# Pairwise-interaction tower, last chunk: the order of first-layer products, pair products and packing changed for tiles 11 to 15

## The chip, the cores and the metric

The kernel runs on one core of one Trainium2 chip. The metric is device microseconds of one execution, the median of several runs. A core has a matrix engine (TensorE, PE in the profile; its weight loads are PEld), a vector engine (VectorE, DVE), an activation engine (ScalarE, ACT), a general engine (GpSimd, POOL) and a queue engine (SyncE, SP). All five run their own instruction lists in order and wait for each other by semaphores. SP, ACT and POOL can also issue DMAs.

## What is computed

For each of 2048 samples, 50 embedding rows of 16 numbers are looked up. All 1225 inner products of two different rows are formed, 16 dense numbers are appended, and a network with three layers gives one number:

```
e = jnp.stack([tbl_0[ids[:, 0]], ..., tbl_49[ids[:, 49]]], axis=1)
z = einsum('bid,bjd->bij', e, e)[:, i < j]
h = concatenate([z, dense_ctx], axis=1)
h = maximum(h @ W_top1 + b_top1, 0.0)      # 1241 x 512
h = maximum(h @ W_top2 + b_top2, 0.0)      # 512 x 256
y = h @ W_top3                             # 256 x 1
```

## The kernel before

The samples are cut into 16 tiles (T = 0 to 15) of 128, four tiles to a chunk. Small tables are looked up by products with one-hot matrices a chunk ahead; rows of the big tables come by one indirect DMA per tile and table from POOL (`gathers`, L448, 19 per tile). Everything below concerns the last chunk, tiles 12 to 15 (FINAL = 12, LAST = 15), and the end of tiles 10 and 11, where no lookups are left and the order of each engine's work is written out by hand at the end of its block.

A tile passes through these steps:

1. Rows. DVE splits the gathered rows into a high and a low f16 part (`split_rows`, L576 to L589) and transposes them (`turn`, L604). For tile 15 this is done in two parts (`last_rows`, L620 to L636).
2. Pair products ("dots"). PE forms the inner products in eight halves of 16 small products each (`half_dots`, L841, 32 rows by 100 columns). Half h waits until both copies of half h-2 are done.
3. Copies. ACT copies one side of each half from PSUM to SBUF (`copy_half`, L1018), DVE the other side (`copy_half`, L644). The tile has two sides, a = 0 and 1.
4. Packing. DMAs move the copied products into the layout that the first layer wants: nine pieces for each of the two sides, 18 DMAs (`pack`, issued by SP, L383). For tile 15 alone, SP issues six, ACT six (L1096) and POOL six (L472). A wait in `pack` keeps it from starting before all copies of the tile are done.
5. Splitting the products. ACT writes the high half in f16 (`split_products`, L1077, semaphore z_hi), after the packing has landed; DVE writes the low half (L552, semaphore z_split). For tile 15 both go in two parts (`split_last`, L1087 and L561).
6. First layer. 33 products of 512 columns into `hid_ps`: for each of 11 slabs k, high half times high weight, high half times low weight, low half times high weight. `first_part` (by way of `first_layer`, L881) runs them slab by slab and waits for z_split. `high_part` (L902) runs the 22 with the high half and waits only for z_hi; `low_part` (L909) runs the other 11 after z_split. Tile 15 has its own bank and does them at the head of `last_mlp` (L854, L858).
7. The rest of the network (`mlp`): ACT (or DVE for tile 14, `activate`, L649) applies the relu; PE turns the result (TURN_STEP, L933); ACT or DVE copies it (L1106, L655); PE does the second layer (L2_STEP, L938); DVE adds the bias and does the third layer (`score`, L704 and L706).

The order of PE in the last chunk, before: dots of 13; the 33 products of 11; turn 11; 6 products of 12; second layer 11; 27 products of 12; dots of 14; turn and second layer of 12; 33 products of 13; turn and second layer of 13; dots of 15 with two high products of 14 after each half from the third on; the other high products, the low products, turn and second layer of 14; `last_mlp` for tile 15.

ACT, before: copies of 13, split of 12, relu and copy of 11, relu of 12, copies of 14, copy of 12, split of 13, relu and copy of 13, split of 14, copies of 15, its six packing DMAs for 15, split of 15. The split of tile T is also held until its packing, which SP issues in the order of the tiles.

Of the kernel before, what the change touches and what calls it, by code (L numbers as in the profile page):

```python
# [75 lines left out]
ST = 11  # L76
TOP = 5
PIECES = []
# [11 lines left out]
KP = DENSE_P + DENSE_R  # L90
# [65 lines left out]
LAST = NTILES - 1  # L156
FINAL = (NCH - 1) * TPC
LAST_KS = (range(0, 6), range(6, ST))
LAST_J = (JS + JM, JS + JM + 5, JJ)
LAST_FIELDS = 2 * (LAST_J[1] - LAST_J[0]) - 1  # L160
HALVES = 2 * EVACS
FILL_FROM, FILL = 2, 2
# [9 lines left out]
TURN_STEP, L2_STEP = 5, 7  # L172
L1_MM = ST * 3
ONE_K = ST - 1
L1_BETWEEN = 6

LAG = 3
# [7 lines left out]
def build(nc, small, med, big, ids_small, ids_med, ids_sample, ids_big, dense, w1, w2, b2, w3, y):  # L185
    ctx = ExitStack()
    with ctx:
# [11 lines left out]
        w1_sb = sb("w1_sb", [128, ST, 2, HID1], F16)  # L199
# [52 lines left out]
        hid_last = gram_ps[:, 0, :]  # L252
# [92 lines left out]
        def _(sp):  # L345
# [20 lines left out]
            def pack(T, sides=range(TWO), pieces=PIECES):  # L366
# [13 lines left out]
                for a in sides:  # L380
                    for piece in pieces:
                        out, src = piece_of(piece, T, a)
                        sp.dma_start(out, src).then_inc(packed[T % 2], 16)  # L383
# [91 lines left out]
        def _(dve):  # L475
# [284 lines left out]
            split_rows(LAST - 1)  # L760
            turn(LAST - 1)
            for h in range(HALVES):
                copy_half(LAST - 1, h)
            split_products(LAST - 2)
            last_rows(0)
            score(LAST - 3)
            last_rows(1)
# [13 lines left out]
        def _(pe):  # L781
# [44 lines left out]
            def half_dots(T, h):  # L826
# [18 lines left out]
                last.then_inc(half_done, 1)  # L845

            def last_mlp():

                T = LAST
                for i, ks in enumerate(LAST_KS):  # L850
                    pe.wait_ge(z_hi, T + 1 + i)
                    for k in ks:
                        for w in range(2):
                            nc.tensor.matmul(hid_last, z_parts[0:KP, T % 2, 0, k, :], w1_sb[0:KP, k, w, :],  # L854
                                             start=(k == 0 and w == 0), stop=False)
                    pe.wait_ge(z_split, T + 1 + i)
                    for k in ks:
                        last = nc.tensor.matmul(hid_last, z_parts[0:KP, T % 2, 1, k, :], w1_sb[0:KP, k, 0, :],  # L858
                                                start=False, stop=(k == ST - 1))
                last.then_inc(mlp_done, 1)  # L860
                pe.wait_ge(scored, T)
# [108 lines left out]
            for h in range(HALVES):  # L970
                half_dots(FINAL + 1, h)
            first_part(FINAL - 1, 0, L1_MM)
            mlp(FINAL - 1, TURN_STEP)
            first_part(FINAL, 0, L1_BETWEEN)
            mlp(FINAL - 1, L2_STEP)
            first_part(FINAL, L1_BETWEEN, L1_MM)
            for h in range(HALVES):
                half_dots(LAST - 1, h)
            mlp(FINAL, TURN_STEP)
            mlp(FINAL, L2_STEP)  # L980
            first_part(LAST - 2, 0, L1_MM)
            mlp(LAST - 2, TURN_STEP)
            mlp(LAST - 2, L2_STEP)
            fill = 0
            for h in range(HALVES):
                half_dots(LAST, h)
                if h >= FILL_FROM:
                    high_part(LAST - 1, fill, fill + FILL)
                    fill += FILL
            high_part(LAST - 1, fill, 2 * ST)  # L990
            low_part(LAST - 1)
            mlp(LAST - 1, TURN_STEP)
            mlp(LAST - 1, L2_STEP)
            last_mlp()
            pe.wait_ge(scored, NTILES)
# [3 lines left out]
        def _(act):  # L999
# [178 lines left out]
            copy_mlp(FINAL - 1, TURN_STEP + 1)  # L1178
            copy_mlp(FINAL, FEED - 1)
            for h in range(HALVES):  # L1180
                copy_half(LAST - 1, h)
            copy_mlp(FINAL, TURN_STEP + 1)
            split_products(LAST - 2)
            copy_mlp(LAST - 2, FEED - 1)
# [81 lines left out]
```

## Time and profile before

| | |
|---|---|
| median of three runs | 451.74 us (450.16 to 453.58) |
| the profiled execution | 453.39 us |
| its span, first to last instruction | 451.3 us, so 2.1 us lie around it |
| mean granted TensorE clock | 0.89 of 2.4 GHz |
| PE busy | 342.9 us, 76% |
| POOL busy | 322.7 us, 71% |
| DVE busy | 295.8 us, 66% |
| ACT busy | 198.8 us, 44% |

The profile shows one execution. The span is counted from its first instruction; all positions in this text are microseconds from there. The end time of a TensorE product is modelled, and a few records can be missing, so a stretch is better read from the start of one group to the start of the next. The busy shares are averages over the whole span; the change touches only what happens after about 372 us.

### The profile page before, as it was taken

What the parts mean: (1) busy time and instruction counts of PE and PEld (TensorE: products, weight loads), DVE (VectorE), ACT (ScalarE), POOL (GpSimd) and SP (SyncE); (2) the same over time, 40 slices, a digit from 0 to 9 for tenths busy, and PEclk for the clock granted to TensorE, in tenths of its full rate; (3) what the DMA queues carried; (4) which work ended last, traced back from release to release, by engine and by line L of the source; (5) the groups of instructions that cost most, each with busy time, mean ns of one, the idle gap of its engine ahead of it and who ended that gap; (6) DMA issues with size and microseconds to landing.
All of it is one profiled execution on the core that took longest, in us unless ns stands there. A gap on an engine that the chain in (4) does not pass through costs nothing.

```text
span 451.3 us, 13158 instructions
## 1 busy us (share of the span) xinstructions
PE 342.9 (76%) x5633; PEld 247.4 (55%) x5633; DVE 295.8 (66%) x606; ACT 198.8 (44%) x288; POOL 322.7 (71%) x318
## 2 busy tenths in 40 slices
PE   0568167566488979979989699798895948989886
PEld 0567067565366657666666476656653525454543
DVE  2599899999357579758576687566715437165551
ACT  2335712246235774455457653445487324140511
POOL 5788777777777777787777777778777777776020
PEclk9978659978679997989999969699998895988999
DMA  6994503423321344243213433111121222212020
GB/s 161 407 367 142 173 7 101 118 77 86 82 44 39 104 115 94 63 136 88 47 32 103 115 95 65 36 43 36 40 53 24 66 50 50 48 15 61 5 61 1
DMA packets 24638, 38.92 MB, mean 86 GB/s; under 512 B 8532, under 2 KB 15876, under 8 KB 24452
## 3 DMA queue, kind: packets, MB, share of 16 engines
q1 hardware_dynamic: 14166, 35.04, 24.0%
q0 software_dynamic: 9920, 2.55, 6.6%
q8 instruction: 44, 0.72, 0.7%
q10 hardware_dynamic: 494, 0.49, 0.3%
q14 instruction: 14, 0.11, 0.1%
HBM read 26.98 MB, written 0.14 MB: 60 GB/s over the span
## 4 chain that ended last, share of the span: by engine, by line
PE 34%; DVE 18%; ACT 13%; SPq 11%; issue 10%; DMA 8%; POOL 5%; another core or an unknown queue 0%; DVEq 0%; ACTq 0%; POOLq 0%
PE hid_ps L881 12%; SPq L383 11%; DVE onehot L490 9%; PE look_ps L803 8%; ACT gram L1010 6%; POOL emb L448 5%; DMA ids_bc<-ids_dram 5%; PE mid_ps L938 5%; PE gram_ps L820 3%; ACT z_both L1077 2%; DVE turned L604 2%; PE gram_ps L841 2%; ACT looked L1047 2%; DMA z_both<-gram 2%; DVE w_sb L672 1%
## 5 line engine op out<-in xcount | busy, mean ns | idle before, releaser
L448 POOL DMA_INDIRECT emb<-tbl,gidx x304 | 318.9, 1049 | 95.7 <-issue 88.4
L881 PE MATMUL hid_ps<-w_sb,z_both 127*128 127x512 f16 x462 | 112.3, 386 | 0.0
L803 PE MATMUL look_ps<-parts,onehot 125*128 125x64 f16 x1836 | 75.0, 203 | 44.5 <-DVE onehot L490 29.9
L490 DVE TENSOR_SCALAR onehot<-ids_bc,rows 125x2048 f16<-125x2048 f16 (+1 forms) x144 | 92.2, 690 | 19.2 <-PE look_ps L803 14.7
L803 PEld LDWEIGHTS look_ps<-parts,onehot 125*128 125x128 f16 x1836 | 69.5, 105 | 56.2 <-issue 20.8
L1010 ACT ACTIVATE gram<-gram_ps 50x784 f32<-50x784 f32 x96 | 78.2, 815 | 29.6 <-PE gram_ps L820 26.7
L803 PE MATMUL look_ps<-parts_med,onehot 125*128 125x128 f16 x800 | 57.1, 233 | 14.4 <-DVE onehot L490 13.8
L881 PEld LDWEIGHTS hid_ps<-w_sb,z_both 127*128 127x128 f16 x462 | 41.5, 99 | 46.1 <-issue 3.3
L803 PEld LDWEIGHTS look_ps<-parts_med,onehot 125*128 125x128 f16 x800 | 53.1, 105 | 20.6 <-DVE parts_med L663 13.9
L490 DVE TENSOR_SCALAR onehot<-ids_bc,rows_med 125x1024 f16<-125x1024 f16 x100 | 45.8, 495 | 28.2 <-PE look_ps L803 24.4
L1047 ACT ACTIVATE looked<-look_ps 128x1024 f16<-128x1024 f32 (+1 forms) x28 | 26.7, 954 | 67.0 <-PE look_ps L803 66.6
L820 PE MATMUL gram_ps<-turned 32*128 32x100 f16 x1536 | 28.6, 216 | 25.4 <-ACT gram L1010 23.1
L604 DVE STREAM_TRANSPOSE turned<-split 128x800 uint32<-128x800 uint32 x30 | 46.6, 1625 | 0.5
L938 PE MATMUL mid_ps<-w_sb,h_turned 128*128 128x256 f32 x120 | 37.8, 469 | 2.8 <-ACT h_turned L1106 2.1
L820 PEld LDWEIGHTS gram_ps<-turned 32*128 32x128 f16 x1536 | 20.8, 99 | 31.3 <-ACT gram L1010 25.9
L552 DVE SCALAR_TENSOR_TENSOR z_both<-z_both 127x704 f16<-127x704 f32 x30 | 25.3, 884 | 12.3 <-ACT z_both L1077 12.3
L1102 ACT ACTIVATE h<-hid_ps 128x512 f32<-128x512 f32 x14 | 8.4, 597 | 56.4 <-PE hid_ps L881 51.8
L938 PEld LDWEIGHTS mid_ps<-w_sb,h_turned 128*128 128x128 f32 x120 | 27.2, 238 | 8.5 <-ACT h_turned L1106 2.9
L1077 ACT ACTIVATE z_both<-z_both 127x1408 f16<-127x1408 f32 x15 | 20.6, 1371 | 11.1 <-DMA z_both<-gram 11.1
L644 DVE TENSOR_SCALAR gram<-gram_ps 50x392 f32<-50x392 f32 x32 | 17.4, 568 | 11.7 <-PE gram_ps L841 11.6
L1018 ACT ACTIVATE gram<-gram_ps 50x392 f32<-50x392 f32 x32 | 15.3, 490 | 21.4 <-PE gram_ps L841 21.2
L841 PE MATMUL gram_ps<-turned 32*128 32x100 f16 x512 | 17.4, 223 | 8.8 <-DVE turned L604 5.2
(74 smaller groups left out, 221.7 us busy)
## 6 DMA issues: line engine op xcount, KB each, us to landing
ids_bc<-ids_dram SPq DMA_DIRECT2D x28, 512.0 KB
emb<-tbl,gidx POOLq DMA_INDIRECT x304
z_both<-gram SPq DMA_DIRECT2D x31, 121.0 KB
z_both<-w SPq DMA_DIRECT2D x1, 2816.0 KB
z_both<-gram SPq DMA_DIRECT2D x31, 90.8 KB
z_both<-gram SPq DMA_DIRECT2D x152, 6.2 KB
z_both<-gram SPq DMA_DIRECT2D x31, 60.5 KB
gram<-small SPq DMA_DIRECT2D x2, 512.0 KB, 5.1
```

The lines of the kernel that those rows point to most:

```text
L383: sp.dma_start(out, src).then_inc(packed[T % 2], 16)
L448: pool.indirect_dma_start(emb[:, T % TPC, f, :], None, big[f], bass.IndirectOffsetOnAxis(ap=gidx[:, T, f:f + 1], axis=0)).then_inc(landed, 16)
L490: nc.vector.tensor_scalar(onehot[0:TP, s % RING, 0:cnt, :], ids_bc[0:TP, o % IDS_BUFS, 0:cnt, :], row, None, ALU.is_equal).then_inc(onehot ...
L604: nc.vector.transpose(out, src[:, :, w0:w0 + WORDS]).then_inc(turned_ready, 1)
L803: last = nc.tensor.matmul(bank[:, half, at:at + width], onehot[0:TP, at_ring, i, t * TILE:(t + 1) * TILE], moving.rearrange("p i s d -> p ...
L820: last = nc.tensor.matmul(gram_ps[:, r, i * TWO * NF:(i + 1) * TWO * NF], turned[p, T % 2, b:b + TWO, :].rearrange("p a m -> p (a m)"), bu ...
L841: last = nc.tensor.matmul(gram_ps[:, r, i * TWO * NF:(i + 1) * TWO * NF], turned[p, T % 2, b:b + TWO, :].rearrange("p a m -> p (a m)"), bu ...
L881: return nc.tensor.matmul(hid_ps[:, :], z_parts[0:KP, T % 2, x, k, :], w1_sb[0:KP, k, w, :], start=(i == 0), stop=(i == L1_MM - 1))
L938: last = nc.tensor.matmul(out_ps, h1_turned[:, n, :], w2_sb[:, n, :], start=(n == 0), stop=(n == N1 - 1))
L1010: nc.scalar.activation(out, src, ACT.Copy, scale=1.0 / (SCALE * SCALE)).then_inc(gram_copied, 1)
L1047: nc.scalar.activation(out, src, ACT.Copy).then_inc(looked_ready, 1)
L1077: nc.scalar.activation(halves(T, 0), products(T), ACT.Copy, scale=ZSCALE).then_inc(z_hi, 1)
```

## The change

It does five things. (1) The high products of tile 11 are placed between the dots of tile 13, two after each half from the third on; tiles 11, 12 and 13 run all high products before the low ones. (2) Turn and second layer of tile 12 move ahead of the dots of tile 14, and the high products of tile 13 go between those dots, two after each half. So the split of tile 13 by ACT moves ahead of ACT's copies of tile 14, and DVE's `score` of tile 12 moves ahead of DVE's copies of tile 14. (3) Tile 14 is packed by two queues: SP issues all nine pieces of side 0 and three of side 1, ACT the other six of side 1, right after its copies. (4) Between the dots of tile 15 stands one high product of tile 14 instead of two. (5) The first part of tile 15's first layer moves ahead of the second layer of tile 14.

```diff
+SP_PIECES, ACT_PIECES = PIECES[:3], PIECES[3:]
...
                 for a in sides:
-                    for piece in pieces:
+                    for piece in (SP_PIECES if T == LAST - 1 and a == 1 else pieces):
...
             turn(LAST - 1)
+            score(LAST - 3)
             for h in range(HALVES):
                 copy_half(LAST - 1, h)
             split_products(LAST - 2)
             last_rows(0)
-            score(LAST - 3)
             last_rows(1)
...
+            def last_layer(i):
+                T = LAST
+                ks = LAST_KS[i]
+                pe.wait_ge(z_hi, T + 1 + i)
+                for k in ks:
+                    for w in range(2):
+                        nc.tensor.matmul(hid_last, z_parts[0:KP, T % 2, 0, k, :], w1_sb[0:KP, k, w, :],
+                                         start=(k == 0 and w == 0), stop=False)
+                pe.wait_ge(z_split, T + 1 + i)
+                for k in ks:
+                    last = nc.tensor.matmul(hid_last, z_parts[0:KP, T % 2, 1, k, :], w1_sb[0:KP, k, 0, :],
+                                            start=False, stop=(k == ST - 1))
+                if i == len(LAST_KS) - 1:
+                    last.then_inc(mlp_done, 1)
             def last_mlp():
-                for i, ks in enumerate(LAST_KS):
-                    pe.wait_ge(z_hi, T + 1 + i)
...
-                last.then_inc(mlp_done, 1)
...
             for h in range(HALVES):
                 half_dots(FINAL + 1, h)
-            first_part(FINAL - 1, 0, L1_MM)
+                if h >= FILL_FROM:
+                    high_part(FINAL - 1, FILL * (h - FILL_FROM), FILL * (h - FILL_FROM + 1))
+            high_part(FINAL - 1, FILL * (HALVES - FILL_FROM), 2 * ST)
+            low_part(FINAL - 1)
             mlp(FINAL - 1, TURN_STEP)
-            first_part(FINAL, 0, L1_BETWEEN)
+            high_part(FINAL, 0, L1_BETWEEN)
             mlp(FINAL - 1, L2_STEP)
-            first_part(FINAL, L1_BETWEEN, L1_MM)
+            high_part(FINAL, L1_BETWEEN, 2 * ST)
+            low_part(FINAL)
+            mlp(FINAL, TURN_STEP)
+            mlp(FINAL, L2_STEP)
             for h in range(HALVES):
                 half_dots(LAST - 1, h)
-            mlp(FINAL, TURN_STEP)
-            mlp(FINAL, L2_STEP)
-            first_part(LAST - 2, 0, L1_MM)
+                high_part(LAST - 2, FILL * h, FILL * (h + 1))
+            high_part(LAST - 2, FILL * HALVES, 2 * ST)
+            low_part(LAST - 2)
             mlp(LAST - 2, TURN_STEP)
             mlp(LAST - 2, L2_STEP)
-            fill = 0
             for h in range(HALVES):
                 half_dots(LAST, h)
                 if h >= FILL_FROM:
-                    high_part(LAST - 1, fill, fill + FILL)
-                    fill += FILL
-            high_part(LAST - 1, fill, 2 * ST)
+                    high_part(LAST - 1, h - FILL_FROM, h - FILL_FROM + 1)
+            high_part(LAST - 1, HALVES - FILL_FROM, 2 * ST)
             low_part(LAST - 1)
             mlp(LAST - 1, TURN_STEP)
+            last_layer(0)
             mlp(LAST - 1, L2_STEP)
+            last_layer(1)
             last_mlp()
...
             copy_mlp(FINAL, FEED - 1)
+            copy_mlp(FINAL, TURN_STEP + 1)
+            split_products(LAST - 2)
             for h in range(HALVES):
                 copy_half(LAST - 1, h)
-            copy_mlp(FINAL, TURN_STEP + 1)
-            split_products(LAST - 2)
+            pack(LAST - 1, ACT_PIECES)
             copy_mlp(LAST - 2, FEED - 1)
```

FILL and FILL_FROM are 2, HALVES is 8, ST is 11, L1_BETWEEN is 6.

## Rows read from the trace of the kernel before

**Rows 1.** Chain of waits, tiles 11 to 13: start us, us, what, instructions.

```profile
379.68 8.94 PE hid_ps L881 x33
...
393.04 5.83 PE hid_ps L881 x27
...
405.50 3.78 PE mid_ps L938 x8
409.28 7.75 PE hid_ps L881 x33
```

**Rows 2.** Timeline of PE: dots of 13, turn of 13, third half of 15.

```profile
374.98 1.33 PE L841 MATMUL gram_ps<-turned 32*128 32x100 f16 x32 [1.05 <-DVE gram L644]
376.58 1.33 PE L841 MATMUL gram_ps<-turned 32*128 32x100 f16 x32 [0.28 <-ACT gram L1018]
378.35 1.33 PE L841 MATMUL gram_ps<-turned 32*128 32x100 f16 x32 [0.43 <-DVE gram L644]
...
417.80 0.63 PE L933 MATMUL mid_ps<-identity,h 128*128 128x128 f32 x4 [0.78 <-ACT h L1102]
...
422.40 0.53 PE L841 MATMUL gram_ps<-turned 32*128 32x100 f16 x16 [0.63 <-DVE gram L644]
```

**Rows 3.** Table by windows: length, busy PE, PEld, DVE, ACT, POOL, then PEclk, DMA.

```profile
354.00:356.00 2.00, 2.00 (x46) 0.99 (x42) 0.74 (x2) 0.66 (x2) 1.51 (x2) 1.00 0.11 18
...
372.80:373.20 0.40, 0.40 (x16) 0.40 (x20) 0.40 (x1) 0.00 (x0) 0.40 (x1) 0.56 0.39 89
...
382.80:383.20 0.40, 0.40 (x2) 0.14 (x1) 0.40 (x1) 0.00 (x0) 0.40 (x1) 0.64 0.52 148
...
403.20:403.60 0.40, 0.40 (x19) 0.38 (x16) 0.31 (x1) 0.31 (x1) 0.10 (x1) 0.96 0.01 1
...
410.00:410.40 0.40, 0.40 (x3) 0.12 (x2) 0.40 (x2) 0.00 (x0) 0.35 (x1) 0.51 0.00 0
```

**Rows 4.** Timeline of SP: the packing issues of tiles 13 and 14.

```profile
380.37 14.10 SPq L383 DMA_DIRECT2D z_both<-gram  x18
...
404.46 13.44 SPq L383 DMA_DIRECT2D z_both<-gram  x18
```

**Rows 5.** Timeline of ACT: split of 14, packing and split of 15.

```profile
419.08 1.38 ACT L1077 ACTIVATE z_both<-z_both 127x1408 f16<-127x1408 f32 x1
...
428.63 5.60 ACTq L1096 DMA_DIRECT2D z_both<-gram  x6
435.49 1.47 ACT L1087 ACTIVATE z_both<-z_both 127x768 f16<-127x768 f32 x2 [7.05 <-DMA z_both<-gram]
```

**Rows 6.** Timeline of DVE: end of rows of 15; its last copy of 15, low split of 14.

```profile
418.21 0.76 DVE L636 STREAM_TRANSPOSE turned<-split 128x160 uint32<-128x160 uint32 x2
...
427.95 0.57 DVE L644 TENSOR_SCALAR gram<-gram_ps 50x392 f32<-50x392 f32 x1 [0.43 <-PE gram_ps L841]
428.56 1.69 DVE L552 SCALAR_TENSOR_TENSOR z_both<-z_both 127x704 f16<-127x704 f32 x2
```

**Rows 7.** Chain of waits, from the dots of tile 15 to its first layer.

```profile
425.46 0.46 PE gram_ps L841 x16
425.92 0.54 PE hid_ps L902 x2
...
430.61 2.39 PE hid_ps L909 x11
...
433.86 0.64 PE mid_ps L933 x4
...
435.27 1.99 PE mid_ps L938 x8
437.26 2.59 PE gram_ps L854 x12
439.86 1.29 PE gram_ps L858 x6
...
443.31 1.09 PE gram_ps L858 x5
```

More of the change, by code:

```diff
@@ L845, in half_dots @@
                 last.then_inc(half_done, 1)
+            def last_layer(i):
[12 more added lines that the diff above has]
+                    last.then_inc(mlp_done, 1)
             def last_mlp():
                 T = LAST
-                for i, ks in enumerate(LAST_KS):
-                    pe.wait_ge(z_hi, T + 1 + i)
[L852 to L859, printed above, removed]
-                last.then_inc(mlp_done, 1)
                 pe.wait_ge(scored, T)
```

## Prediction, made before the changed kernel had run

> **What bounds the kernel now.** I read the page first and left its shares alone: the change acts only after 372 us, so the stretch decides. I then followed the chain of waits from there to the end. It lies almost wholly on PE, and shows three things: tile 11's 33 products, tile 12's 27, tile 13's 33, each in one block [rows 1]. I then asked the timeline of PE for the holes beside them: between the dots of tile 13 PE waits 1.05, 0.28 and 0.43 us for copies, and 0.78 us for a relu before a turn [rows 2]. The table by windows shows the granted clock, which has the two levels 1.2 and 2.4 GHz (0.50 and 1.00): full at 354 us, falling near 373.0 after PE stood idle for the rows of tile 13, back at about 383.1 in the block of tile 11's products, falling again at 403.6 after the dots of tile 14 had run alone, back at 410.4 [rows 3]. Last I read SP, ACT and DVE for what becomes late when PE is quicker. SP packs 13 from 380.37 and 14 from 404.46 [rows 4]; the split of 14 follows at 419.08, in time for the dots of 15 [rows 5]. The rows of tile 15 are there at 418.97 [rows 6]; no order of PE can start those dots sooner. They start at 421.11, so PE has 2.1 us to win there and no more.
>
> **Prices.** A first-layer product at full clock takes 5.83/27 = 0.216 us [rows 1]; at the low level twice that, 0.43 (8 at 0.43 and 25 at 0.216 give 8.84 of the 8.94 us of the first row of rows 1). A half of dots with two products costs 0.46 + 0.54 = 1.00 us at full clock [rows 7]; at the low level 1.33/2 + 0.86, about 1.5 us [rows 2]. A packing issue takes 13.44/18 = 0.747 us on SP [rows 4] and 5.60/6 = 0.93 us on ACT [rows 5]; landing and the start of the split come 419.08 - 417.90 = 1.2 us after the last issue [rows 4, 5].
>
> **The change, part by part.**
>
> *Dots of 13 with products of 11.* The first wait of 1.05 us stays (DVE is still at the low split of 11). The waits of 0.28 and 0.43 us go, filled by products. But twelve products at 0.43 us now stand before the last half. The third half starts at 374.98 as before, five steps of 1.5 us follow, and the last half takes 0.65: dots end at 383.1 instead of 379.68, copies 0.6 later at 383.7 instead of 380.3. What remains is 2 + 10 + 11 = 23 products. How long they take hangs on the clock. The trace has one level for dots mixed with two products, full, but it was full when that stretch began [rows 3]; a return from the low level inside such a mixture it does not show. In the old order it returned 3.5 us after the products had begun to run alone [rows 1, 3]. Bounds: it returns within the mixture at about 379.7, or only 3.5 us after the dots, at 386.6. I take the second, the nearer row, since both returns in rows 3 fall in unbroken blocks. Then 8 products take 3.4 us and 15 take 3.2: the block ends at 389.75, 1.1 us later than 388.62. With the early return it ends at 387.1, 1.5 us sooner.
>
> *Tile 12.* Turn 11, second layer and tile 12's products cost 398.87 - 388.62 = 10.25 us as before; high before low changes no count, and z_hi and z_split of 12 are long there. End 400.0. Now turn and second layer of 12 stand alone: 421.11 - 417.03 = 4.08 us by the same steps of tile 13 [rows 1, 2, 7], to 404.1. Before, the first wait was hidden by the dots, but the second layer ran at the low level, 3.78 instead of 1.99 us [rows 1, 7]. The packing of 13 starts 3.4 us later, at 383.7, and lands 14.1 + 1.2 later, at 399.0; the split of 13 waits for ACT's copy of 12 (about 402) and is done by 403.5, so the moved split holds neither PE nor ACT's copies behind it. If it came later, all eight copies of 14 and everything behind them would shift with it.
>
> *Dots of 14.* Seven steps of 1.00 and 0.46: 404.1 to 411.6, copies done at 412.2 instead of 404.4. DVE's score of 12 ahead of them lies beside the first half. The clock should now hold. Eight high products end at 413.4; the low ones wait for DVE's split, 412.2 + 1.7 = 413.9 [rows 6], and end at 416.3, against 417.03 for the old block.
>
> *Packing of 14.* SP's twelve issues: 412.2 + 12 x 0.747 + 1.2 = 422.35. ACT's six block its relu of 13 behind them: at 0.93 us they end at 417.8, at SP's 0.747 at 416.7; I take 0.93, the row of ACT itself. So PE waits 1.5 us more before the turn, and the second layer ends at 421.9, against 421.11. The split of 14 runs from 422.35 to 423.75, 3.3 us later than before, and ACT's copies of 15 stand behind it. That is the new late thing: the third half of 15 starts after a copy of about 0.57 [rows 6] and its signal, at 424.45 instead of 422.40 [rows 2].
>
> The Trainium skill speaks against this part (page "DMA: Bandwidth & Descriptors", section "Issuing engines are not separate DMA queues"): issuing from several engines saves only the sequencer's time, "which is usually small relative to the DMA itself". Here issuing is nearly all of it by the rows just named, so by the trace the split is worth six issues, 4.5 us; by the rule about nothing, the fourth case below.
>
> *Dots of 15 with one product.* A step is 0.46 + 0.27 = 0.73 us instead of 1.00 [rows 7]; the copies' 0.57 [rows 6] fits within it. Five steps and 0.46 from 424.45 give 428.55 against 427.91, copies end 429.2 against 428.56: 0.65 us late. A step can cost up to the old 1.00 if a change between the two kinds costs something of its own; that is 1.35 us at most.
>
> *Tail.* The packing of 15, from three queues, lands and is split as before: z_hi is set 7.7 us after the copies [rows 5]. PE needs 17 x 0.216 + 2.39 + 0.86 + 0.64 = 7.6 us from the dots' end to its turn of 14 and then waits about 0.8. Before, the second layer of 14, 1.99 us, lay in that wait; now it lies after twelve high and six low products of 15. Before, the first layer of 15 started 437.26 - 428.56 = 8.7 us after the copies and lasted to 444.40, 7.14 us [rows 7]. Now it starts after 7.75 and lasts 7.14 + 1.99: 16.9 against 15.84, so 1.05 us is lost. What follows (444.40 to the end) stays.
>
> **Sum.** 0.65 + 1.05 = +1.7 us: the span goes from 451.3 to 453.0, the profiled execution from 453.39 to 455.1. The profiled execution is 1.65 us above the median, inside the spread of the three runs, so I add the difference to the median: 451.74 + 1.7 = 453.4 us.
>
> **The rivals.** *Second (slower): the clock falls again near tile 15.* PE is idle from 416.3 to about 418.6 for ACT's delayed relu, for another 0.7 at the copy, and 1.6 us before the third half of 15. The mechanism decides from the point where the granted clock reads 0.50 between 414 and 429. The price is in rows 1: the low stretch after the dots of 14 cost 1.8 us in the second layer and 7.75 - 33 x 0.216 = 0.6 in the products, together 2.4. That gives +4.1, 455.8 us. For it: the clock did fall at 403.6 with PE busy most of the time [rows 3]. Against it: from 417 to 422 the old order had waits of 0.78 and 0.63 us [rows 2] and kept the clock.
>
> *Third: the mixture brings the clock back early.* With 387.1 in place of 389.75, dots of 14 end at 408.9, copies at 409.5, SP's twelve issues land at 419.65, the third half of 15 starts at 421.75, 0.65 sooner, its dots end 2.06 sooner by the shorter steps. Less the 1.05 of the tail: -1.0, 450.7 us. For it: two products per half held the level at 354 us. Against it: no return in such a stretch.
>
> *Fourth: the change doesn't do what it says; two queues pack 14 no sooner than one.* Then the packing of 14 lands 4.5 us later than above, at 426.8, and the split, copies and dots of 15 with it: +6.2, 457.9 us. Against it: six issues each from SP, ACT and POOL landed within 6.9 us in the last packing [rows 5].
>
> **How the numbers follow.** First 0.41, second 0.28, third 0.22, fourth 0.05, and 0.04 for a gain over 4.5 us that I overlooked: the rows of tile 15 allow 2.1 us and its shorter steps 1.6, less the 1.05 of the tail. A measurement of this kernel can tell about 1%, 4.5 us, from no change. The first case lies within it but for 0.05, where the steps of tile 15 cost 1.00 (+3.0) and some clock is lost as well. Half of the second passes 4.5 us, and the fourth does. So slower 0.05 + 0.14 + 0.05 = 0.24, same 0.36 + 0.14 + 0.22 = 0.72, faster 0.04. The range goes from the third case less 0.8 us, as the return may come in any step of the dots, to the second plus 1.2, half a low stretch: 449.9 to 457.0. The first case alone: 451.8 (clock back just after the dots) to 455.0.
>
> **What would show it.** Right: dots of 13 end near 383; clock back only after them; no fall at 403.6; the last copy of 14 near 412; ACT's six issues ahead of the relu of 13, which starts 1 to 2 us after the low products end; the split of 14 starting near 422 and PE waiting for ACT's copy of 15 before the third half; second layer of 14 between two parts of L854. Wrong: PE already in the dots of 14 at 401.5 (third case), PEclk 0.50 after 414 (second), or the split of 14 starting over 5 us after SP's last issue (fourth).

## Result, and the profile after

The changed kernel takes 458.10 us in the median (455.56 to 460.63) against 451.85 for the kernel before. The ratio is 1.0138, 95% interval 1.007 to 1.0206; a second measurement gave 1.0131, 1.0095 to 1.0168. So it is slower by 1.3 to 1.4%, about 6 us, where I had forecast 1.7 us inside a range that ended at 457.0. The profiled execution took 458.25 us with a span of 456.2. Executions more than 1.5% above the fastest of their kernel are left out of every ratio (two of twelve for the kernels at 1.0066, 1.0004 and 0.9947 below, one of six for those at 1.0044 and 1.0182); over all its twelve executions the mean of the kernel at 0.9947 is 0.9975 of the mean before.

To compare executions I count from the moment at which DVE has transposed the rows of tile 13, since what lies ahead of it is the same code. That moment is 372.72 us in the trace of before and 373.35 in the trace of after. The time from it to the end of the span is called the stretch. All columns below are microseconds behind that moment, read off the timelines of PE, ACT and DVE.

| | predicted | before | after |
|---|---|---|---|
| dots of 13 end | 10.4 | 7.0 | 11.8 |
| relu of 11 starts | 17.0 | 15.9 | 18.5 |
| relu of 12 starts | 27.3 | 26.2 | 28.7 |
| dots of 14 start | 31.4 | 26.1 | 32.7 |
| last copy of 14 done | 39.5 | 31.7 | 40.8 |
| relu of 13 starts | 45.1 | 44.3 | 46.5 |
| split of 14 starts | 49.6 | 46.4 | 51.5 |
| dots of 15 start | 49.2 | 48.3 | 51.9 |
| third half of 15 starts | 51.7 | 49.7 | 53.5 |
| last copy of 15 done | 56.5 | 55.8 | 58.6 |
| relu of 15 starts | 73.4 | 71.7 | 76.0 |
| end of the span | 80.3 | 78.6 | 82.9 |

In this stretch the change costs 82.9 - 78.6 = 4.3 us; 0.6 us more lie ahead of it, in code that did not change.

The chain of waits of the changed kernel (start us, us, what):

```profile
378.21 0.97 PE hid_ps L908 x2
379.17 0.78 PE gram_ps L842 x16
...
404.14 1.99 PE mid_ps L944 x8
...
421.95 3.39 PE mid_ps L944 x8
...
440.26 2.76 PE gram_ps L855 x12
443.02 1.29 PE gram_ps L859 x6
444.32 1.73 PE mid_ps L944 x8
```

A half of the dots of 13 with two products takes 0.97 + 0.78 = 1.75 us, five times, where [rows 2] had dots alone. The second layer of 12 now runs in 1.99 us instead of 3.78 [rows 1], but that of 13 takes 3.39. In the tail the second layer of 14, 1.73 us, lies between two parts of tile 15's first layer.

The table by windows of the changed kernel (columns as in [rows 3]) answers to the clock of [rows 3]:

```profile
376.00:378.00 2.00, 2.00 (x30) 1.00 (x24) 0.57 (x1) 0.49 (x1) 1.70 (x2) 0.50 0.16 26
...
388.00:388.40 0.40, 0.40 (x3) 0.16 (x2) 0.40 (x1) 0.00 (x0) 0.40 (x1) 0.68 0.56 174
404.00:406.00 2.00, 1.86 (x8) 1.44 (x8) 0.00 (x0) 1.35 (x2) 1.61 (x2) 1.00 0.07 8
422.20:422.60 0.40, 0.40 (x3) 0.29 (x3) 0.00 (x0) 0.00 (x0) 0.00 (x0) 0.73 0.29 106
424.00:426.00 2.00, 2.00 (x34) 1.26 (x34) 0.00 (x0) 1.12 (x1) 0.00 (x0) 0.55 0.14 35
```

The clock stayed low through the whole mixture of 13 and came back at about 388.3, 3.1 us after its last dots. The fall of 403.6 is gone. A new one stands at 422.4 and lasts to about 425.8.

The timelines of SP, ACT and PE of the changed kernel show what stands before that fall:

```profile
414.27 9.08 SPq L384 DMA_DIRECT2D z_both<-gram  x12
```

```profile
414.29 5.55 ACTq L1108 DMA_DIRECT2D z_both<-gram  x6
419.89 0.60 ACT L1114 ACTIVATE h<-hid_ps 128x512 f32<-128x512 f32 x1 [5.79 <-issue]
...
424.88 1.38 ACT L1089 ACTIVATE z_both<-z_both 127x1408 f16<-127x1408 f32 x1 [2.98 <-DMA z_both<-gram]
426.17 0.85 ACT L1030 ACTIVATE gram<-gram_ps 50x392 f32<-50x392 f32 x2
```

```profile
415.97 2.55 PE L915 MATMUL hid_ps<-w_sb,z_both 127*128 127x512 f16 x11 [0.56 <-DVE z_both L553]
420.64 0.63 PE L939 MATMUL mid_ps<-identity,h 128*128 128x128 f32 x4 [2.12 <-ACT h L1114]
...
426.86 0.53 PE L842 MATMUL gram_ps<-turned 32*128 32x100 f16 x16 [0.66 <-DVE gram L645]
```

The timeline of DVE has its first copies of tile 15:

```profile
426.15 1.05 DVE L645 TENSOR_SCALAR gram<-gram_ps 50x392 f32<-50x392 f32 x2 [5.42 <-PE gram_ps L842]
```

ACT's six issues run to 419.84, its relu of 13 starts right behind them, and PE waits 2.12 us before the turn instead of 0.78 [rows 2]. The split of 14 starts at 424.88 when the packing has landed, and the copies of 15 stand behind it on ACT. The third half of 15 needs a copy by each of DVE and ACT. DVE's starts at 426.15, when PE's late dots allow it, ACT's at 426.17, when the late split allows it: in this execution the two delays end at the same moment.

### The profile page after: what moved, and what is told of

Read it like the earlier page. It is cut to its first block, busy times and chain, and to the rows that moved or that the text cites. A ratio compares the mean times of both kernels' runs of the same rounds, so it can differ in the third digit from the quotient of the medians.

```text
span 456.2 us, 13159 instructions
## 1 busy us (share of the span) xinstructions
PE 342.8 (75%) x5633; PEld 243.7 (53%) x5633; DVE 296.0 (65%) x606; ACT 198.6 (44%) x288; POOL 324.2 (71%) x318
## 4 chain that ended last, share of the span: by engine, by line
POOL 48%; PE 17%; issue 16%; DMA 8%; DVE 7%; ACT 2%; ACTq 2%; SPq 0%; POOLq 0%; DVEq 0%
POOL emb L449 48%; DMA ids_bc<-ids_dram 5%; PE look_ps L804 4%; PE hid_ps L908 4%; PE gram_ps L842 3%; PE mid_ps L944 2%; DVE onehot L491 2%; ACTq L1108 2%; DVE w_sb L673 1%; PE gram_ps L855 1%; PE hid_ps L915 1%; DVE parts_med L664 1%; DMA z_both<-gram 1%; DVE z_both L553 1%; DVE turned L605 1%
## 5 line engine op out<-in xcount | busy, mean ns | idle before, releaser
L804 PEld LDWEIGHTS look_ps<-parts,onehot 125*128 125x128 f16 x1836 | 69.8, 105 | 55.8 <-issue 20.8
L1022 ACT ACTIVATE gram<-gram_ps 50x784 f32<-50x784 f32 x96 | 78.2, 814 | 27.3 <-PE gram_ps L821 26.0
L887 PE MATMUL hid_ps<-w_sb,z_both 127*128 127x512 f16 x363 | 88.1, 380 | 0.4 <-issue 0.2
L804 PE MATMUL look_ps<-parts_med,onehot 125*128 125x128 f16 x800 | 54.8, 228 | 14.5 <-DVE onehot L491 14.0
L804 PEld LDWEIGHTS look_ps<-parts_med,onehot 125*128 125x128 f16 x800 | 50.9, 102 | 20.9 <-DVE parts_med L664 14.1
L887 PEld LDWEIGHTS hid_ps<-w_sb,z_both 127*128 127x128 f16 x363 | 31.4, 98 | 33.3 <-issue 0.6
L821 PE MATMUL gram_ps<-turned 32*128 32x100 f16 x1536 | 27.9, 212 | 28.3 <-ACT gram L1022 25.7
L605 DVE STREAM_TRANSPOSE turned<-split 128x800 uint32<-128x800 uint32 x30 | 46.5, 1620 | 0.5
L908 PE MATMUL hid_ps<-w_sb,z_both 127*128 127x512 f16 x88 | 26.5, 429 | 0.0
```

The lines of the kernel that those rows point to most:

```text
L605: nc.vector.transpose(out, src[:, :, w0:w0 + WORDS]).then_inc(turned_ready, 1)
L804: last = nc.tensor.matmul(bank[:, half, at:at + width], onehot[0:TP, at_ring, i, t * TILE:(t + 1) * TILE], moving.rearrange("p i s d -> p ...
L821: last = nc.tensor.matmul(gram_ps[:, r, i * TWO * NF:(i + 1) * TWO * NF], turned[p, T % 2, b:b + TWO, :].rearrange("p a m -> p (a m)"), bu ...
L887: return nc.tensor.matmul(hid_ps[:, :], z_parts[0:KP, T % 2, x, k, :], w1_sb[0:KP, k, w, :], start=(i == 0), stop=(i == L1_MM - 1))
L908: nc.tensor.matmul(hid_ps[:, :], z_parts[0:KP, T % 2, 0, i // 2, :], w1_sb[0:KP, i // 2, i % 2, :], start=(i == 0), stop=False)
L1022: nc.scalar.activation(out, src, ACT.Copy, scale=1.0 / (SCALE * SCALE)).then_inc(gram_copied, 1)
```

## The experiments

Three theories were put against each other. A: the products placed between the dots of 13 (part 1). B: ACT's six packing issues and the waits behind them (part 3). C: the second layer of 14 in the tail (part 5). All ratios are to the kernel before, run on the same chip beside them.

**Part 1 taken out, and part 1 alone**

```diff
                 half_dots(FINAL + 1, h)
-                if h >= FILL_FROM:
-                    high_part(FINAL - 1, FILL * (h - FILL_FROM), FILL * (h - FILL_FROM + 1))
-            high_part(FINAL - 1, FILL * (HALVES - FILL_FROM), 2 * ST)
-            low_part(FINAL - 1)
+            first_part(FINAL - 1, 0, L1_MM)
```

> The changed kernel with tile 11's 33 products back behind the dots of 13 (part 1 undone). Measure: from the end of tile 13's transposes to the end of the span, 78.6 us before and 82.9 in the changed kernel. Theory A (the products put between the dots of 13 run at the low clock and keep it low longer): tile 11's products end 15.9 us after the transposes as before, instead of 18.5, all behind them moves up by 2.6, so 80.3 us and a median near 455.5. Theory B (ACT's six packing issues hold its relu of 13, PE waits and loses the clock): unchanged within 0.7 us, 82.9, median near 458. Theory C (the second layer of 14 moved into the tail): unchanged as well.

Ratio 1.0084 (1.0051 to 1.0117). The relu of 11 starts at 15.8, as expected, and the last copy of 15 is done at 56.8 instead of 58.6; the stretch of the profiled execution is 82.8 all the same, because the clock fell once more at 440.5, in the wait for the split of 15. By the ratios (1.0084 against 1.0131 and 1.0138) about 0.5% is part 1's, but the intervals overlap.

The same edit the other way round, in the kernel before:

> The kernel before with only part 1: high products of 11 between the dots of 13. Theory A: tile 11's products end 18.5 us after the transposes of 13 instead of 15.9, and as PE is the chain from there on, the stretch grows from 78.6 to about 81.2, the median from 451.8 to about 454.4. Theories B and C: no loss, 78.0 to 79.0, since the 0.7 us of waits are filled.

Ratio 1.0048 (1.0015 to 1.008), 2.2 us; the relu of 11 starts at 18.1, the stretch is 81.8. A has a price, on both sides, but it is less than half of the loss.

**The clock held up ahead of the dots of 13**

```diff
+            def warm(n):
+                pe.wait_ge(looked_ready, NCH * NGS)
+                for i in range(n):
+                    nc.tensor.matmul(look_ps[:, 1, :], w1_sb[0:KP, i % ST, 0, 0:TILE], w1_sb[0:KP, i % ST, 0, :],
+                                     start=True, stop=True)
...
+            warm(20)
             for h in range(HALVES):
                 half_dots(FINAL + 1, h)
```

> The changed kernel with 20 products into an unused bank, of no use to the result, in PE's idle time ahead of the dots of 13, so that the clock does not fall there. Theory A: the granted clock stays 1.00, a half with two products takes 1.0 us instead of 1.75, tile 11's products end 12.8 us after the transposes instead of 18.5, and the dots of 15 start when their rows are ready, 47.4 us after the transposes instead of 52.0: stretch 78.3, median near 453.5. Theory B: ACT's issues still hold the relu and the clock still falls near there: stretch 81 to 83. Theory C: 81 to 83 as well.

Ratio 1.0107 (1.0057 to 1.0158), and a stretch of 84.6 us, above what any of the theories had said. Inconclusive for the whole, clear for one price. In the profiled execution PE came so late to this place that the added products ended 3.8 us after the rows of 13 were there. The clock did stay full, and a half with two products then took 0.46 + 0.54 = 1.00 us, from its timeline of PE:

```profile
377.54 0.61 PE L915 MATMUL hid_ps<-w_sb,z_both 127*128 127x512 f16 x2
378.07 0.53 PE L842 MATMUL gram_ps<-turned 32*128 32x100 f16 x16
378.53 0.61 PE L915 MATMUL hid_ps<-w_sb,z_both 127*128 127x512 f16 x2
...
417.82 3.41 PE L951 MATMUL mid_ps<-w_sb,h_turned 128*128 128x256 f32 x8 [0.69 <-ACT h_turned L1126]
...
424.00 0.76 PE L842 MATMUL gram_ps<-turned 32*128 32x100 f16 x16 [2.11 <-ACT gram L1038]
```

So the low clock is what makes part 1 dear (1.75 against 1.00). The last two lines show that the trouble at tile 13's second layer, and a wait of 2.11 us for ACT before the third half of 15, stay: the clock fell at 417.3 and again from 424.1 to 434.4.

**Part 5 taken out, and part 5 alone**

```diff
             mlp(LAST - 1, TURN_STEP)
-            last_layer(0)
             mlp(LAST - 1, L2_STEP)
+            last_layer(0)
             last_layer(1)
```

> The changed kernel with the second layer of 14 back ahead of both parts of tile 15's first layer (part 5 undone). Theory C: the time from the last copy of 15 to the end falls from 24.3 to about 22.9 us, as the second layer lies in the 1.3 us that PE waits for the split of 15; stretch 81.5, median near 456.8. Theories A and B: the same 1 to 1.5 us here and the rest of the loss, 3 us, stays.

Ratio 1.0145 (1.0086 to 1.0204), stretch 84.1: nothing won. The second layer of 14 fills the wait for the split of 15 again, but the clock fell at 438.2, and it took 3.67 us there.

> The kernel before with only part 5: the second layer of 14 between the two parts of tile 15's first layer. Theory C: PE waits for the split of 15 at 63.6 us after the transposes of 13 instead of running the second layer there, and the second layer comes on top: from the last copy of 15 to the relu of 15 16.9 instead of 15.9 us, stretch 79.6 instead of 78.6, ratio 1.002; if the clock falls in that wait, 1.006. Theories A and B: no change, ratio 1.000.

Ratio 1.0066 (1.0031 to 1.0101), about 3 us. In the profiled execution, from the last copy of 15 to the relu of 15 it takes 16.9 us instead of 15.9, and the stretch is 79.0; its timeline of PE shows the wait that the second layer filled before:

```profile
434.20 2.76 PE L854 MATMUL gram_ps<-w_sb,z_both 127*128 127x512 f16 x12 [1.82 <-ACT z_both L1094]
```

The clock did not fall there in this execution, so the rest of the 3 us is not explained by it. Part 5 costs 1 us or more in the kernel before; in the changed kernel no gain shows from taking it out.

**Both taken out**

The changed kernel once more, and without parts 1 and 5:

> The changed kernel once more, beside the next three on one chip. Ratio to before 1.007 to 1.020 as first measured; if the parts add up as A (part 1, 0.5%), C (part 5, 0.7%) and B (ACT's issues and the waits behind them, 1.2% by the kernel with three queues) less what parts 2 to 4 win, it should come out at 1.012 to 1.016.

Ratio 1.0131 (1.0095 to 1.0168).

> The changed kernel without part 1 and part 5. Theories A and C together: 0.5% and 0.7% less than the changed kernel, ratio 1.000 to 1.004. Theory B alone: PE still waits 2.1 us for the relu of 13, the clock falls behind it in most executions, ratio 1.008 to 1.012.

Ratio 1.0116 (1.0088 to 1.0144), what theory B alone had said. The timeline of PE:

```profile
418.60 0.95 PE L939 MATMUL mid_ps<-identity,h 128*128 128x128 f32 x4 [2.08 <-ACT h L1111]
420.24 3.78 PE L944 MATMUL mid_ps<-w_sb,h_turned 128*128 128x256 f32 x8 [0.69 <-ACT h_turned L1115]
```

Its timeline of ACT:

```profile
424.90 0.87 ACT L1027 ACTIVATE gram<-gram_ps 50x392 f32<-50x392 f32 x2 [0.64 <-PE gram_ps L842]
```

The wait of 2.08 us for the relu is still there, the clock fell at 418.8 and stayed low to 435.8, and the stretch is 85.3. A and C are not the main cause: with both gone the ratio is only 0.0015 below the changed kernel's. The line of ACT says more. In this execution the split of 14 was over when the first dots of 15 came, and ACT waited 0.64 us for PE: the late split did not hold the dots of 15, and nearly the whole loss was there without it.

**Tile 14 packed by three queues**

```diff
-SP_PIECES, ACT_PIECES = PIECES[:3], PIECES[3:]
+SP_PIECES, ACT_PIECES, POOL_PIECES = (), PIECES[:3], PIECES[3:]
...
+            for piece in POOL_PIECES:
+                out, src = piece_of(piece, LAST - 1, 1)
+                pool.dma_start(out, src).then_inc(pool_in, 16)
```

> The changed kernel with tile 14 packed by three queues: SP the nine pieces of side 0, ACT three of side 1, POOL the other six once its gathers are issued. ACT is free 2.8 us sooner. Theory B (ACT's six issues hold its relu of 13 for 1.5 us, the clock falls in the wait, and the split of 14 comes late): the relu of 13 starts right behind the low products, PE waits 0.8 instead of 2.1 us before the turn, the second layer of 13 takes 1.99 and not 3.4 us, the third half of 15 starts about 51 us after the transposes of 13 instead of 53.5; stretch 80.3 instead of 82.9, ratio to before near 1.008. Theory A (products between the dots of 13): the relu may be sooner, but tile 11's products still end 18.5 us after the transposes and the rest of the loss stays; if A were the whole cause the ratio would stay at 1.013.

Ratio 1.0019 (0.9994 to 1.0045), better than B had said: 1.1 to 1.2% is won back by the queues alone. Its timelines of ACT, SP and POOL:

```profile
416.26 3.23 ACTq L1119 DMA_DIRECT2D z_both<-gram  x3
420.52 0.60 ACT L1125 ACTIVATE h<-hid_ps 128x512 f32<-128x512 f32 x1 [4.45 <-PE hid_ps L923]
...
424.39 1.38 ACT L1100 ACTIVATE z_both<-z_both 127x1408 f16<-127x1408 f32 x1 [1.88 <-DMA z_both<-gram]
```

```profile
416.24 6.98 SPq L385 DMA_DIRECT2D z_both<-gram  x9
```

```profile
416.80 3.06 POOL L473 DMA_DIRECT2D z_both<-gram  x6 [0.34 <-issue]
```

The relu waits for PE and not for ACT, and the split starts 8.2 us behind the last copy of 14 instead of 10.7. The profiled execution was the slowest of its twelve (459.24 us) and does not show the gain: the third half of 15 starts at 51.4, near the 51 expected, but the clock fell at 428.3 among the dots of 15, and the stretch is 82.4 and not 80.3. Two things changed at once here: the relu is free, and the split is sooner. In the next two the relu is free and the split later.

**One queue for all; three pieces on ACT**

```diff
-            pack(LAST - 1, ACT_PIECES)
```

with all of `pieces` on SP:

> The changed kernel with all 18 pieces of tile 14 issued by SP (part 3 undone). If two queues save six issues of 0.75 us: the relu of 13 comes 1.5 us sooner, but the split of 14 starts 4.5 us later, about 56 us after the transposes of 13, the third half of 15 at 58, stretch 87, ratio near 1.023. If the packing is limited by the transfers and not by the issues (the fourth case of the prediction): split of 14 at 51.5 as in the changed kernel, and the stretch falls to about 81 as ACT is free.

Ratio 1.0281 (1.0244 to 1.0317). The split of 14 starts at 55.3, the third half of 15 at 57.1, after a wait of PE in which the clock fell (422.4); the stretch is 90.2. The fourth case of the prediction is refuted: the second queue brings the split 3.8 us forward, against 4.5 computed. And it pays even where it holds the relu: 1.0131 with it, 1.0281 without.

```diff
-SP_PIECES, ACT_PIECES = PIECES[:3], PIECES[3:]
+SP_PIECES, ACT_PIECES = PIECES[:6], PIECES[6:]
```

> The changed kernel with ACT issuing three pieces of tile 14 and SP fifteen. ACT is free before the low products of 13 end, so its relu starts right behind them. If the held relu and the clock that falls behind it are the cost: the second layer of 13 ends near 49.2 us after the transposes of 13 instead of 51.9, and the ratio falls to about 1.006. If the late split of 14 is the cost: the split starts 2.2 us later, near 53.7, the third half of 15 near 55.8 instead of 53.5, and the ratio rises to 1.016 to 1.020.

Ratio 1.0182 (1.0126 to 1.0239). The relu is free, the dots of 15 start at 48.3, 3.6 us sooner than in the changed kernel, and all of it is lost again, as its timelines of PE, ACT and SP show:

```profile
422.30 0.73 PE L842 MATMUL gram_ps<-turned 32*128 32x100 f16 x32
429.10 0.85 PE L842 MATMUL gram_ps<-turned 32*128 32x100 f16 x16 [6.08 <-ACT gram L1030]
```

```profile
418.32 0.60 ACT L1114 ACTIVATE h<-hid_ps 128x512 f32<-128x512 f32 x1 [4.45 <-PE hid_ps L915]
...
427.29 1.38 ACT L1089 ACTIVATE z_both<-z_both 127x1408 f16<-127x1408 f32 x1 [6.97 <-DMA z_both<-gram]
```

```profile
414.03 12.08 SPq L384 DMA_DIRECT2D z_both<-gram  x15
```

ACT stands 6.97 us at the split of 14, its copies of 15 stand behind, and PE waits 6.08 us before the third half. In that wait the clock fell, at 428.1; the stretch is 87.7. So a late split costs as much as the whole change with the relu free, though here it starts 1.8 us later than in the changed kernel (53.3 against 51.5). The kernel without parts 1 and 5 showed the other half: the held relu and the clock behind it cost nearly as much with the split out of the way. No run has the relu held and an earlier split with all else as in the changed kernel, so how much each has in the changed kernel stays open.

**Three queues without parts 1 and 5**

> The changed kernel with three queues for tile 14 and without parts 1 and 5. If the relu held by ACT hid the cost of parts 1 and 5, and they show once it is free: 0.5% and up to 0.7% below the kernel with three queues (1.0019), ratio 0.992 to 0.998, third half of 15 about 49 us after the transposes of 13. If parts 1 and 5 cost nothing there: 1.000 to 1.004, as with three queues alone.

Ratio 1.0044 (0.9997 to 1.0092): not the 0.992 to 0.998 of the first expectation, and just above the 1.000 to 1.004 of the second. The third half of 15 starts at 49.6, near the 49 expected and as in the kernel before, and the last copy of 15 is done at 54.7, 1.1 sooner than before. Then the clock fell at 437.8 and the lead was gone (stretch 80.2). Whether parts 1 and 5 cost anything beside three queues is left open by these intervals.

**The idea of the change where the clock is full**

In the kernel before, only the dots of 14 get products, turn and second layer of 12 stay behind them, and ACT's issues come after its copy of 12:

```diff
                 half_dots(LAST - 1, h)
+                if h >= FILL_FROM:
+                    high_part(LAST - 2, FILL * (h - FILL_FROM), FILL * (h - FILL_FROM + 1))
             mlp(FINAL, TURN_STEP)
             mlp(FINAL, L2_STEP)
-            first_part(LAST - 2, 0, L1_MM)
+            high_part(LAST - 2, FILL * (HALVES - FILL_FROM), 2 * ST)
+            low_part(LAST - 2)
...
+            split_products(LAST - 2)
             copy_mlp(FINAL, FEED - 1)
...
             copy_mlp(FINAL, TURN_STEP + 1)
-            split_products(LAST - 2)
+            pack(LAST - 1, ACT_PIECES)
```

> The kernel before with one idea of the change alone, put where the clock is full: high products of 13 between the dots of 14 from the third half on, turn and second layer of 12 behind these dots as before, the split of 13 ahead of the relu of 12 on ACT, tile 14 packed by SP (12) and ACT (6, behind its copy of 12). Theory A and B together: the clock does not fall at the dots of 14, ACT's issues end before the relu of 13 is due, the dots of 15 start when their rows are ready, 46.3 us after the transposes of 13 instead of 48.3; stretch 76.5 instead of 78.6, ratio 0.995. Rival (mixing dots and products costs as such, whatever the clock): stretch 79 to 81, ratio 1.002 to 1.005.

Ratio 1.0004 (0.9968 to 1.0039). The dots of 15 start at 46.3 and the third half at 47.6, as expected; then the clock fell at 420.4, after waits of 1.03 us for the rows of 15 and 0.49 for a copy, and the gain was lost: the stretch is 82.7, where 76.5 was expected and the rival had 79 to 81. So the second wait was filled as well:

```diff
                 half_dots(LAST, h)
-                if h >= FILL_FROM:
+                if h >= 1:
```

> The kernel with products of 13 between the dots of 14 alone (measured at 1.0004, with the clock falling in the dots of 15), and now two products of 14 after each half of the dots of 15 from the second half on, so that PE's wait of 0.5 us before the third half is filled. If waits near the dots of 15 are what drops the clock there: fewer falls, the stretch from the transposes of 13 to the end 76.0 to 77.5, ratio 0.993 to 0.997. If the mixture of dots and products itself lets the clock fall: unchanged, 1.000.

Ratio 0.9947 (0.9922 to 0.9972); the medians of all executions are 452.25 and 453.97 us. It is the only kernel here whose interval lies below 1, by a small margin. The stretch is 76.6 us. Its timelines of PE and ACT and its table by windows:

```profile
421.69 0.73 PE L842 MATMUL gram_ps<-turned 32*128 32x100 f16 x32 [0.90 <-DVE turned L637]
422.34 0.61 PE L903 MATMUL hid_ps<-w_sb,z_both 127*128 127x512 f16 x2
423.04 0.53 PE L842 MATMUL gram_ps<-turned 32*128 32x100 f16 x16
```

```profile
409.61 5.17 ACTq L1100 DMA_DIRECT2D z_both<-gram  x6
416.74 0.60 ACT L1106 ACTIVATE h<-hid_ps 128x512 f32<-128x512 f32 x1 [6.62 <-PE hid_ps L910]
...
420.18 1.38 ACT L1081 ACTIVATE z_both<-z_both 127x1408 f16<-127x1408 f32 x1 [1.44 <-DMA z_both<-gram]
```

```profile
420.00:422.00 2.00, 1.10 (x24) 0.68 (x26) 1.56 (x7) 1.38 (x1) 0.00 (x0) 1.00 0.00 0
422.00:424.00 2.00, 1.91 (x46) 0.89 (x36) 1.45 (x3) 1.26 (x3) 0.00 (x0) 1.00 0.03 8
```

The same six issues cost nothing here: they end at 414.8, two microseconds before the relu is due. The split of 14 starts 1.5 us ahead of the dots of 15, and the clock stays at 1.00 from 386.3 to the end of PE's work.

The waits that remain, filled with products of no use (`warm`: three before and two after the turn of 13, three ahead of the dots of 15, three before and two after the turn of 14):

> The same with products into an unused bank in PE's remaining waits: three before and two after the turn of 13, three ahead of the dots of 15, three before and two after the turn of 14. They add 13 x 0.216 = 2.8 us of work, all of it inside waits of 0.69 to 1.0 us. If the waits drop the clock: no granted clock of 0.50 between the dots of 14 and the end, stretch 76 to 77, ratio 0.993 to 0.996, and the runs lie closer together. If not: 1.000 or more, as the added products only take time.

Ratio 0.9975 (0.9944 to 1.0006). No fall between the dots of 14 and the end in the profiled execution, as expected, but the ratio misses the 0.993 to 0.996 expected, and the stretch is 77.6, 1.0 us above the run before it. In this execution tile 11's products, ahead of every filled wait, ended 1.5 us later, so the trace does not settle what the filled waits are worth. Nothing here shows that filling more waits is worth the work.

The fastest kernel with one queue for tile 14:

> The fastest kernel so far (products of 13 between the dots of 14, two products of 14 after each half of 15 from the second on; 0.9947) with all of tile 14 issued by SP. If a second queue is worth its six issues where ACT has nothing to do meanwhile: the split of 14 starts 3.5 us later, about 48.4 us after the transposes of 13, the second half's products of 14 and ACT's copies of 15 wait for it, third half near 50.5 instead of 47.7: ratio 1.000 to 1.004. If the split has that much slack: ratio 0.993 to 0.997.

Ratio 1.0178 (1.014 to 1.0216), worse than either expectation. The split starts at 48.5, as expected, and PE waits for it:

```profile
423.62 1.03 PE L903 MATMUL hid_ps<-w_sb,z_both 127*128 127x512 f16 x2 [2.81 <-ACT z_both L1081]
```

In that wait the clock fell, at 422.0, and everything to 435.7 ran at the low level; it fell once more from 442.5 to 445.9. So 2.8 us of waiting became 9 us in the end (85.8 against 76.6).

## Why the prediction was wrong, step by step

**The step that failed.** The sum took ACT's six issues as a delay and nothing else: PE waits 1.5 us more for the relu of 13, and turn and second layer then run at the full level, to 421.9. For the clock behind that wait it had no term; the fall was left to a rival with a chance of 0.28. The wait came nearly as computed (2.12 us instead of 0.78), and the clock fell within 2.1 us behind its end in all six traces that have ACT's six issues in that place: the changed kernel twice, and those with part 1, part 5, both, or the idle time ahead of 13 changed. In the four with three issues or none on ACT it did not fall there. In the profiled execution of after it cost 3.39 - 1.99 = 1.4 us in the second layer of 13; in the kernel without parts 1 and 5 the level stayed low up to 435.8.

**What held.** The path was the one described: dots of 13 ended late, the clock came back only after them, the fall of 403.6 went, the dots of 14 took 1.00 us per half (406.1 to 413.6), ACT's issues held the relu, the split of 14 became late, and the second layer of 14 came on top in the tail. The late return of the clock was forecast on a ground that was wrong. The prediction says that the trace of before shows no return from the low level inside a mixture of dots and products, and that the clock was full when the stretch at 354 us began. Its timeline of PE and its table by windows show otherwise:

```profile
351.36 0.85 PE L841 MATMUL gram_ps<-turned 32*128 32x100 f16 x16
352.14 0.70 PE L881 MATMUL hid_ps<-w_sb,z_both 127*128 127x512 f16 x2
```

```profile
352.00:352.40 0.40, 0.40 (x7) 0.13 (x2) 0.37 (x3) 0.10 (x1) 0.10 (x2) 0.54 0.43 155
352.40:352.80 0.40, 0.40 (x4) 0.04 (x4) 0.40 (x1) 0.39 (x1) 0.40 (x1) 1.00 0.60 128
```

Dots of tile 12 with products began there at the low level, and the full one came back 1.0 us later, behind a second layer that had run without a break for 3.7 us (347.64 to 351.36). So the third case had a row for it, and that it did not happen at tile 13 was in part luck.

**Terms that were mis-sized, 2.6 us.** A half with two products at the low level takes 1.75 us, not 1.5: over five steps 1.2, and the copies and the packing of 14 were later by that. From SP's last issue to the split it takes 424.88 - 423.35 = 1.5 us, not 1.2; in the trace of before the split stood right behind ACT's copy of 13, so that 1.2 was not the landing alone. So the split of 14 and with it the third half of 15 came 1.8 us later than computed (53.5 against 51.7). PE, slowed by the clock, had its dots of 15 ready for their copies at that same moment, so either step alone gives these 1.8 us. A step of the dots of 15 takes 0.78 us, not 0.73: with its copies 0.3. In the tail 1.5 us are lost, not 1.05, since the packing of 15 landed 7.4 us behind the copies and not 6.9: 0.5. With the 1.7 predicted these 2.6 make the 4.3 us of the stretch.

**The step from profile to median, 2.0 us.** I added the difference of two profiled executions to a median. Of the 4.9 us between the two spans 0.6 lie in unchanged code, ahead of the stretch. And the execution of before was 1.5 us above its median, that of after stands on its own (458.25 and 458.10), so that 4.9 us between the profiles are 6.2 between the medians. The same place of unchanged code, the end of the transposes of 13, lies anywhere from 370.5 to 375.5 us in the traces of these runs; one execution doesn't fix a median to better than that, and the range of the prediction had no term for it.

**Cause, as the runs show it.** The copies of 14 are done 9.1 us later (40.8 against 31.7): 2.5 by part 1 (28.7 against 26.2 at the relu of 12), 4.1 by the turn and second layer of 12 moved ahead, 2.5 by products between the dots (7.5 us against 5.0). The second queue gives back 4.0 (split 10.7 us behind the copies instead of 14.7), and its issues fall where ACT's relu of 13 is due. So two things come late: the split of 14, by 5.1 us, with ACT's copies of 15 behind it; and the relu of 13, by 2.2 us, with a fall of the clock behind PE's wait. That they make the loss together is shown by easing both: three queues win back 1.1 to 1.2% of it (1.0019). Each costs about as much by itself: a late split with the relu free 1.0182, where it is 1.8 us later still, and the held relu with the split not in the way 1.0116. How the changed kernel's loss divides between them is not shown. Six issues on ACT behind copies of 14 that are done at 33.6 instead of 38.6 go with 1.0004 instead of 1.0116, in kernels that differ in the products beside the dots of 15 as well. Part 2 by itself and part 4 were not taken out alone. What a microsecond of waiting costs is not settled: whether the clock falls in a wait, and for how long, differs from one execution to the next.

**The rivals.** The second had about the right size (+4.1, with 4.3 measured in the stretch), and its mechanism was there, but the size is in part luck: it counted 2.4 us for the clock, where the second layer shows 1.4, and took the rest from the first case, which had the split and the tail too early. Its wait of 1.6 us before the third half comes to 1.8 by its own rows (421.9 + 0.73 to 424.45). The third did not happen: no trace here shows the clock coming back within the mixture of tile 13 with products. The fourth came out nearest in time, 457.9, above the range that I gave, and by a mechanism that the runs refute. The Trainium skill (page "DMA: Bandwidth & Descriptors", section "Issuing engines are not separate DMA queues") says that the time saved on the sequencer is usually small beside the DMA. Here it is not: six issues on ACT instead of SP were worth 3.8 us of the split's start (51.5 against 55.3).

## What to carry to other kernels

Useful work that fills an engine's waits delays whatever is behind those waits: before it is put there, follow the results of the waiting stage (here copies, packing, split) to the next place that needs them, and compare their slack with the delay. A second DMA queue paid here even on an engine whose next work it held (1.0131 against 1.0281), and paid in full where nothing was due: the same six issues held a relu in one place and nothing in another. And where a computed wait lies on the matrix engine, take the chance of a lower clock behind it into the sum and not into the list of rivals.

## What the runs showed of the hardware that was not expected

At the low level a half of the dots with two products takes 1.75 us, where the prices of the parts (0.65 for the dots, 0.43 for a product) make 1.5; both parts are longer beside each other, 0.78 and 0.97. In the seven traces with products between the dots of 13 and a low clock, it came back 1.3 to 4.2 us after the last of these dots and never among them; among the dots of 12 in the trace of before it came back 1.0 us after they began. Where the clock was full when the mixture began, it stayed full through the 7.5 us at the dots of 14 in all ten traces that have them, but in the second trace of the changed kernel it fell at 375.5, 0.9 us behind the first products among the dots of 13 and after waits of 1.07 and 1.47 us. A wait of 2.8 us on PE, with a mixture behind it, cost 9 us in one trace.
